# Attention's projection stage: key loads on two queues, constant rows by DMA, values amid the rows, output bias as a product

## The diff under test

- SyncE loads the keys of the first four combinations of pieces, ScalarE those of the last two. The helper `load_keys` does one combination, two transfers.
- ScalarE stores the pieces of batch 0's queries as soon as they are there; SyncE and ScalarE load three combinations of them each. SyncE stores the other batches' pieces.
- The six constant rows of `att_ks` come by one transfer from a constant; VectorE's two additions go.
- VectorE's order is changed: the values are made after batch 2's rows and ahead of batch 3's; queries 2 and 3 follow the weights' sums. TensorE makes the values after query 0 and their means after query 1. The four copies of the means become two.
- GpSimd's addition of bo to all residual rows goes. The product by Wo is followed, for each tile, by a product of a row of ones and bo into the same accumulator (one partition deep, 128 columns).

```diff
+    def load_keys(eng, c):
+        for hp in range(2):
+            row = (2 * c + hp) * DH
+            eng.dma_start(ks[row:row + DH, :, :, hp, :].rearrange("p b r k -> p (b r) k"),
+                          k_src[COMBOS[c][1], hp].rearrange("d b r k -> d b r k")).then_inc(k_in, 16)
...
@@ SyncE
+            sp.dma_start(ks[ROWS:MROWS].rearrange("p b r h k -> p (b r h k)").bitcast(U16), a["c_hp_rows"]).then_inc(k_in, 16)
             sp.wait_ge(kp_ready, 1)
             sp.dma_start(k_d.rearrange("i p t -> p i t"), kp[:]).then_inc(kp_out, 16)
             sp.wait_ge(kp_out, 16)
-            sp.wait_ge(zeroed, 1)
-            for c, (_, ki) in enumerate(COMBOS):
-                for hp in range(2):
...
-            for b in range(B):
+            sp.wait_ge(filled, 1)
+            for c in range(FIRST_BY_ACT):
+                load_keys(sp, c)
+            load_queries(sp, keep, 0, qp_first, range(NC // 2))
+            for b in range(1, B):
                 sp.wait_ge(qp_ready, b + 1)
                 sp.dma_start(q_d[b].rearrange("i p t -> p i t"), qp[:, b]).then_inc(qp_out, 16)
-                if b == 0:
-                    sp.wait_ge(qp_out, 16)
-                    load_queries(sp, keep, b)
-            sp.wait_ge(qp_out, 16 * B)
+            sp.wait_ge(qp_out, 16 * (B - 1))
@@ GpSimd
-            pool.wait_ge(xn_ready, B)
-            pool.wait_ge(w_in, 16 * N_W)
-            nc.gpsimd.tensor_tensor(x_res[:], x_res[:], bo[:].unsqueeze(1).broadcast_to([P, TILES, D]), ALU.add).then_inc(boxed, 1)
-            pool.wait_ge(boxed, 1)
@@ TensorE
+            turn(0)
+            query(0)
+            values()
+            turn(1)
+            query(1)
+            means()
+            for b in range(2, B):
+                turn(b)
+                query(b)
@@ ScalarE
+            turned(0)
+            query(0)
+            act.wait_ge(qp_ready, 1)
+            act.dma_start(q_d[0].rearrange("i p t -> p i t"), qp[:, 0]).then_inc(qp_first, 16)
+            act.wait_ge(kp_out, 16)
+            act.wait_ge(filled, 1)
+            for c in range(FIRST_BY_ACT, NC):
+                load_keys(act, c)
+            turned(1)
+            query(1)
+            load_queries(act, keep, 0, qp_first, range(NC // 2, NC))
+            for b in range(2, B):
+                turned(b)
+                query(b)
@@ VectorE
-            v.wait_ge(filled, 4)
-            for hp in range(2):
-                dst = ks[ROWS:MROWS, :, :, hp, :]
-                ins = nc.vector.tensor_scalar(dst, dst, hp_rows[ROWS:MROWS, hp:hp + 1], None, ALU.add)
...
+            rows(1)
+            normal(v, 1, xn, x_res).then_inc(xn_ready, 1)
+            query(0)
+            rows(2)
+            normal(v, 2, xn, x_res).then_inc(xn_ready, 1)
             v.wait_ge(filled, N_FILL)
             v.wait_ge(v_psum, 1)
...
             v.sem_inc(v_ready, 1)
+            rows(3)
+            normal(v, 3, xn, x_res).then_inc(xn_ready, 1)
+            query(1)
             v.wait_ge(bw_in, 16 * N_BW)
...
             v.sem_inc(wsum_ready, 1)
-            v.wait_ge(k_in, 16 * 2 * NC)
+            query(2)
+            query(3)
+            step(nc.vector.tensor_reduce(total[:], sums[:], AX.X, ALU.add))
+            settle()
+            v.sem_inc(total_ready, 1)
+            v.wait_ge(k_in, 16 * (2 * NC + 1))
@@ attend, TensorE
             def output(b):
                 pe.wait_ge(oT_ready, b + 1)
                 for t in range(NT):
-                    last = nc.tensor.matmul(ps_t[:, t * P:(t + 1) * P], oT[:, t * P:(t + 1) * P], wo[:], start=True, stop=True)
+                    nc.tensor.matmul(ps_t[:, t * P:(t + 1) * P], oT[:, t * P:(t + 1) * P], wo[:], start=True, stop=False)
+                    last = nc.tensor.matmul(ps_t[:, t * P:(t + 1) * P], ones[0:1, :], bo[:], start=False, stop=True)
                 last.then_inc(y_psum, 1)
```

More of the change, by code:

```diff
@@ L176, in project @@
     wv, bv = sb("wv", [DC, D]), sb("bv", [P, D])
-    bo = sb("bo", [P, D])
-    hp_rows = sb("hp_rows", [MROWS, 2])
     rem_mask = sb("rem_mask", [P, G])
@@ L200, in project @@
     filled, zeroed, boxed = sem("filled"), sem("zeroed"), sem("boxed")
-    N_W = 7
+    N_W = 6
     N_FILL = 7
@@ L208, in project @@
     wsum_ready, wsum_psum = sem("wsum_ready"), sem("wsum_psum")
+    qp_first = sem("qp_first")
+    FIRST_BY_ACT = 4
+    k_src = k_d.rearrange("i (r h d) (b k) -> i h d b r k", r=PR, h=2, b=B)
+    def load_keys(eng, c):
[3 more added lines that the diff above has]
+                          k_src[COMBOS[c][1], hp].rearrange("d b r k -> d b r k")).then_inc(k_in, 16)
     with nc.Block() as block:
@@ L220, in _ @@
                              (bq[:], a["L0_xattn_bq"].rearrange("(d o) -> d o", o=1)),
-                             (hp_rows[:], a["c_hp_rows"]), (rem_mask[:], a["c_rem_mask"]), (wv[:], a["L0_xattn_Wv"]),
+                             (rem_mask[:], a["c_rem_mask"]), (wv[:], a["L0_xattn_Wv"]),
                              (bv[:], a["L0_xattn_bv"].rearrange("(o d) -> o d", o=1).broadcast_to([P, D])),
-                             (bo[:], a["L0_xattn_bo"].rearrange("(o d) -> o d", o=1).broadcast_to([P, D]))):
+                             (keep["bo"][:], a["L0_xattn_bo"].rearrange("(o d) -> o d", o=1))):
                 sp.dma_start(dst, src).then_inc(w_in, 16)
@@ L239, in _ @@
             sp.wait_ge(kp_out, 16)
-            sp.wait_ge(zeroed, 1)
-            k_src = k_d.rearrange("i (r h d) (b k) -> i h d b r k", r=PR, h=2, b=B)
-            for c, (_, ki) in enumerate(COMBOS):
-                for hp in range(2):
-                    row = (2 * c + hp) * DH
-                    sp.dma_start(ks[row:row + DH, :, :, hp, :].rearrange("p b r k -> p (b r) k"),
-                                 k_src[ki, hp].rearrange("d b r k -> d b r k")).then_inc(k_in, 16)
-            for b in range(B):
+            sp.wait_ge(filled, 1)
[3 more added lines that the diff above has]
+            for b in range(1, B):
                 sp.wait_ge(qp_ready, b + 1)
                 sp.dma_start(q_d[b].rearrange("i p t -> p i t"), qp[:, b]).then_inc(qp_out, 16)
-                if b == 0:
-                    sp.wait_ge(qp_out, 16)
-                    load_queries(sp, keep, b)
-            sp.wait_ge(qp_out, 16 * B)
+            sp.wait_ge(qp_out, 16 * (B - 1))
         @block.gpsimd
         def _(pool):
-            for buf, value in ((ks[:].rearrange("p b r h k -> p (b r h k)").bitcast(I32), 0), (ones[:], 1.0), (per_kv[:], 1.0 / KV), (ctxT_rem[:], 0.0)):
+            for buf, value in ((ks[0:ROWS].rearrange("p b r h k -> p (b r h k)").bitcast(I32), 0), (ones[:], 1.0), (per_kv[:], 1.0 / KV), (ctxT_rem[:], 0.0)):
                 nc.gpsimd.memset(buf, value).then_inc(filled, 1)
@@ L290, in query, with turn @@
                 nc.tensor.matmul(ps_x[:, 2 + b % 2, :], wq[:], xnT[:, b, :], start=True, stop=True).then_inc(q_psum, 1)
-            pe.wait_ge(w_in, 16 * N_W)
-            for b in range(B):
+            def turn(b):
                 pe.wait_ge(xn_ready, b + 1)
@@ L299, in _, with values, means @@
                 last.then_inc(xT_psum, 1)
[L300 to L315, removed]
+            def values():
+                pe.wait_ge(cT_ready, 2)
+                for b in range(B):
+                    nc.tensor.matmul(ps_v[:, 0, b * D:(b + 1) * D], ctxT[:, b * KV:b * KV + KA], wv[:], start=True, stop=True)
+                    last = nc.tensor.matmul(ps_v[:, 1, b * D:(b + 1) * D], ctxT_rem[:, b, :], wv[:], start=True, stop=True)
+                last.then_inc(v_psum, 1)
+            def means():
+                pe.wait_ge(k_ready, 2)
+                pe.wait_ge(v_ready, 1)
+                for b in range(B):
+                    for k, (w, val) in enumerate(((per_kv, va), (per_kv, vr))):
+                        last = nc.tensor.matmul(ps_c[:, b // 2, (b % 2) * H * VW:(b % 2 + 1) * H * VW], w[:], val[:, b].rearrange("p h d -> p (h d)"),
+                                                start=(k == 0), stop=(k == 1))
+                last.then_inc(mean_psum, 1)
+            pe.wait_ge(w_in, 16 * N_W)
+            turn(0)
[7 more added lines that the diff above has]
+                query(b)
             pe.wait_ge(total_ready, 1)
@@ L334, in _, with turned @@
             act.wait_ge(bqs_ready, 1)
-            for b in range(B):
+            def turned(b):
                 act.wait_ge(xT_psum, b + 1)
                 nc.scalar.activation(xnT[:, b, :], ps_x[:, b % 2, :], ACT.Copy).then_inc(xnT_ready, 1)
-                if b != 1:
-                    query(max(b - 1, 0))
-            query(B - 1)
+            turned(0)
[12 more added lines that the diff above has]
+                query(b)
         @block.vector
@@ L363, in _ @@
             nc.vector.tensor_scalar(bqs[:], bq[:], SCALE, None, ALU.mult).then_inc(bqs_ready, 1)
-            v.wait_ge(filled, 4)
-            for hp in range(2):
-                dst = ks[ROWS:MROWS, :, :, hp, :]
```

(33 more changed lines are left out.)

## The program it belongs to

```python
def xattn(query, key_value, Wq, bq, Wk, bk, Wv, bv, Wo, bo):   # 16 heads of 8, 154 keys, 96 features
    q = (query @ Wq + bq).reshape(B, Nq, H, D).transpose(0, 2, 1, 3)
    k = (key_value @ Wk + bk).reshape(B, Nkv, H, D).transpose(0, 2, 1, 3)
    v = (key_value @ Wv + bv).reshape(B, Nkv, H, D).transpose(0, 2, 1, 3)
    attn = jnp.einsum('bhqd,bhkd->bhqk', q, k) * D ** -0.5
    attn = jax.nn.softmax(jnp.clip(attn, -CLAMP, CLAMP), axis=-1)
    attn = jnp.where(jnp.any(jnp.isnan(attn)), 1.0 / Nkv, attn)
    return jnp.einsum('bhqk,bhkd->bqhd', attn, v).reshape(B, Nq, Cq) @ Wo + bo

x = x + xattn(layernorm(x), ctx_768, ...)
x = x + fp4_feed_forward(layernorm(x), ...)      # unchanged
x = x + bitnet_attention(layernorm(x), ...)      # unchanged
x = x + experts(layernorm(x), ...)               # unchanged
```

## The kernel as it stood

| | us |
|---|---|
| median of 3 runs (600.46 to 601.6) | 601.07 |
| the profiled execution | 600.27 |
| span of its profile | 598.4 |
| PE busy | 448.0 |
| DVE busy | 400.8 |
| ACT busy | 250.9 |
| POOL busy | 180.0 |

### Profiler output for the unedited kernel

How to read it: one execution, slowest core, us unless ns; L and a number is a source line. 1 busy time by engine, 2 the same in 40 slices (tenths; PEclk the granted TensorE clock), 3 DMA queues, 4 the chain that set the end, 5 groups by cost and what they waited for, 6 DMA issues and landing times. The chain is left out here.

```text
span 598.4 us, 9056 instructions
## 1 busy us (share of the span) xinstructions
PE 448.0 (75%) x2602; PEld 297.9 (50%) x2602; DVE 400.8 (67%) x958; ACT 250.9 (42%) x564; POOL 180.0 (30%) x216
## 2 busy tenths in 40 slices
PE   3357687878888756988736597547997999999990
PEld 1135222333334333666614464135554999999960
DVE  5777667595878747998775656877874455445445
ACT  1234365656655423332244354661312555455420
POOL 4353572002024220222400300013006666674320
PEclk9985889999999857999556799658999999999997
DMA  7568900000000000000000000005931111111033
GB/s 200 92 94 165 134 1 2 3 2 3 0 5 10 2 1 0 2 0 2 0 0 1 1 2 0 0 1 145 343 75 41 44 43 47 44 42 33 22 95 118
DMA packets 34744, 27.11 MB, mean 45 GB/s; under 512 B 11212, under 2 KB 30231, under 8 KB 34709
## 3 DMA queue, kind: packets, MB, share of 16 engines
q1 hardware_dynamic: 31957, 21.98, 16.5%
q0 software_dynamic: 2752, 4.73, 3.1%
HBM read 20.25 MB, written 6.70 MB: 45 GB/s over the span
## 5 line engine op out<-in xcount | busy, mean ns | idle before, releaser
L2319 DVE TENSOR_TENSOR experts_hT<-experts_sg,experts_ps_u 128x512 f32<-128x512 f32 x39 | 26.8, 688 | 56.3 <-ACT experts_sg L2151 56.3
L2080 PE MATMUL experts_ps_g<-experts_xT,experts_c 128*128 128x128 f32 x312 | 60.5, 276 | 2.9 <-DVE experts_c L2312 1.6
L2081 PE MATMUL experts_ps_u<-experts_xT,experts_c 128*128 128x128 f32 x312 | 60.3, 275 | 0.0
L1976 POOL DMA_INDIRECT experts_x_in<-normal_tokens,experts_x_at x39 | 38.1, 978 | 49.2 <-DVE experts_x_at L2306 37.7
L975 ACT ACTIVATE attend_probs<-attend_ps_s 128x512 f32<-128x512 f32 x80 | 46.1, 595 | 12.5 <-PE attend_ps_s L790 8.0
L1981 POOL DMA_INDIRECT outputs_by_rank<-experts_y_sb,experts_y_at x39 | 39.2, 1006 | 36.0 <-ACT experts_y_sb L2156 19.0
L2080 PEld LDWEIGHTS experts_ps_g<-experts_xT,experts_c 128*128 128x128 f32 x312 | 47.3, 192 | 3.4 <-issue 1.8
L2081 PEld LDWEIGHTS experts_ps_u<-experts_xT,experts_c 128*128 128x128 f32 x312 | 47.4, 192 | 0.0
L952 ACT ACTIVATE attend_moved<-attend_ps_p 128x308 bf16<-128x308 f32 x71 | 29.5, 427 | 37.3 <-PE attend_ps_p L769 36.8
L2091 PE MATMUL experts_ps_y<-experts_c,experts_hT 128*128 128x128 f32 x312 | 43.2, 281 | 0.0
L769 PE MATMUL attend_ps_p<-att_ks,att_qs 96*128 (+1 forms) x112 | 33.6, 316 | 7.8 <-DVE attend_top L1034 5.0
(11 more groups left out here) (415 smaller groups left out, 1080.4 us busy)
## 6 DMA issues: line engine op xcount, KB each, us to landing
experts_w<-in_L_ffn_w_e SPq DMA_DIRECT2D x2, 2048.0 KB, 12.2
att_qs<-q_pieces SPq DMA_DIRECT2D x24, 128.0 KB, 6.8
experts_w<-in_L_ffn_w_e SPq DMA_DIRECT2D x8, 256.0 KB, 6.2
experts_back<-outputs_by_rank SPq DMA_DIRECT2D x8, 256.0 KB, 4.8
q_pieces<-project_qp SPq DMA_DIRECT2D x4, 384.0 KB, 6.3
all_x_res<-in_x SPq DMA_DIRECT2D x4, 256.0 KB, 3.8
normal_tokens<-experts_xn SPq DMA_DIRECT2D x4, 256.0 KB, 3.6
out<-all_x_res SPq DMA_DIRECT2D x4, 256.0 KB, 2.1
```

The source lines that it names most:

```text
L1976: nc.gpsimd.indirect_dma_start(x_in[:, r, :], None, x_d, bass.IndirectOffsetOnAxis(ap=x_at[:, s:s + 1], axis=0)).then_inc(tile_in[r], 16)
L2080: nc.tensor.matmul(ps_g[:, r % 2, c * P:(c + 1) * P], c1[:, k, c * P:(c + 1) * P], xT[:, k, :], start=True, stop=True)
L2081: last = nc.tensor.matmul(ps_u[:, r % 2, c * P:(c + 1) * P], c3[:, k, c * P:(c + 1) * P], xT[:, k, :], start=True, stop=True)
L2319: nc.vector.tensor_tensor(hT[:, r % R, :], sg[:, r % R, :], ps_u[:, r % 2, :], ALU.mult).then_inc(h_ready, 1)
```

## A guess before measuring

It took the projection stage to end when the last query pieces reach memory: 601.07 us, less 4.1 gained there, plus 3.1 for the added output products (1.6 in the loop, 1.5 in the last batch), gives 600.1 us, range 597.0 to 603.0.

## On the chip

Run time went up by 0.88%.

The changed kernel took 606.95 us (median of 20 executions, 601.8 to 610.16), the one before 600.6 us in as many (597.89 to 604.34): a ratio of 1.0088, 95% interval 1.0064 to 1.0112. It is slower, by about 5.3 us by the ratio (the two medians alone differ by 6.35).

The account below looks back on a forecast made before the run.

Parts of the forecast that it names:

- The end of the projection: Last query piece at about 41.5 us plus 6 us to land: stage ends near 47.5 instead of 51.6, gain 4.1 us.
- ScalarE's own issues: In the projection, ScalarE is held up by issuing four key loads, about 1.15 us each, 4.6 us for four.
- the feared stall: In the projection, ScalarE's issues stall on full DMA queues: last piece at 44 us, stage gains only 1.5 us.
- A second product of the same columns: In attend's output, each product gets a second: 1.05 us per loop batch, 2.07 us in the last at half speed.
- Half of it hidden in TensorE's idle time: In attend's loop, PE's short idle times hide half of the added products' 1.05 us: 1.6 us cost for three batches.
- The prediction's strongest way to a slower kernel: ScalarE's issues stall, the stage gains only 1.5 us, products cost their full 5.2 us: 604.8 us; chance of slower 0.25.

Follow-up runs that it names:

- the kernel with the product alone: The kernel before with only the bias product in attend and without GpSimd's addition of the bias, projection as before: 613.23 us, ratio 1.0202.

## Review

### Why the prediction was wrong

Forecast were 600.1 us with a range of 597.0 to 603.0; measured were 606.95 us against 600.6 before, ratio 1.0088.

The main cause of the slowdown is the output bias as a one-row product between products of 128 rows. The changed kernel without it took 594.1 us, 1.2% less than before (interval 0.8 to 1.6%), so the product costs 1.0088 / 0.9882 = 1.021, about 12 us (9 to 15 by the intervals of the two ratios), and turns a gain of 7 us into a loss of 5. Put into the kernel before in place of GpSimd's addition, it made that 2.0% slower (613.2 us against 602.2), though the projection there ended 4.0 us sooner.

- **The end of the projection: right in direction, too small in size.** The prediction had the last query piece at 41.5 us; it was there at 41.7. It then charged 6 us for the last store to land, as measured when three stores were issued together at 43.30. Issued one by one as the pieces came, the stage's end waited 2.2 us for the last. The gain was 7.4 us in the trace and 7.1 us in the timed kernel without the product, instead of 4.1; other traces of the same projection began `attend` between 43.8 and 45.8 us, 6.3 to 8.3 us earlier than before. The stores weren't the last thing the stage waited for, either: they were in at 50.9 us, and VectorE ended at 51.6. That the change also brought VectorE's end forward, to 43.8 us, was needed for the gain and stands in no term of the prediction. Part of the gain comes from what the change drops: with the projection as before, but with the bias as a product, so without GpSimd's addition of it and the 64 KB load, `attend` began at 48.1 us instead of 52.1. The prediction had said that this was already in its times; it had compared only the last pieces, which come at nearly the same time.
- **ScalarE's own issues: the feared stall didn't come.** Four key loads took it 3.85 us (4.6 forecast), and eight on SyncE 7.02 us.
- **"A second product of the same columns" costs the same again: this step failed.** A product was priced at 0.22 us at full clock, from four products in a row. Alternating between 128 rows and 1, each took 0.42 us, those by Wo too: the group of a batch grew from 0.9 to 3.4 us, in the last batch at half clock from 1.9 to 5.8 us. With the bias product made 128 rows deep, in the same order and into the same columns, the distance was 0.22 us again and the kernel took 596.9 us, ratio 0.9915 against before. With the four one-row products in front of the four others the distance was 0.22 us within either kind, and the kernel took 601.8 us. Each change between 1 and 128 rows costs about 0.2 us: a product is two records, 0.11 us apart; the first record behind a change starts 0.20 us after the one ahead of it, and the second 0.21 us later. Between 102 and 128 rows there is no such cost (0.22 us, as between two of 128). This fits the Trainium skill, "TensorEngine Tiling (Array Packing)", section Key Properties, by which a change of the tiling mode drains TensorE; that a product of one row runs in another mode than one of 128 rows is an inference, which no run here shows directly.
- **Half of it hidden in TensorE's idle time: not for the product as it was.** In the trace of a short execution the three loop batches lost 2.4, 2.3 and 1.6 us, most of what the groups grew by (2.3 to 2.6 us each), and the last one 3.3 of 3.9. For the 128-row product, which is what the sum had priced, the total was about right: its trace lost 0.9, 0.9 and nothing in the loop, 1.8 us where 1.6 were forecast, and by the medians the kernel was 596.9 - 594.1 = 2.8 us slower than without any product, where 3.1 were forecast. That the whole of it showed twice and none the third time is not the even half that the prediction had, and the intervals of the two ratios overlap, so the agreement may be luck in part.
- **The clock: not in the sum.** In short executions (602.9 us) TensorE had full clock through the loop of `attend`; in a long one (608.4 us) it fell to half within the first group of alternating products, for 6.8 us, and again with the last product of the second group, and that execution lost 8 us more in `attend` than the short one. This fits the median, which is 4 us above the profiled execution. The kernel with 128 rows, with as many products, stayed at full clock there in its one trace and within 595.3 to 598.1 us in ten executions. That the one-row products bring the fall about is argued from where it begins; the kernel before spreads over 6 us too, its executions of 604 us having a mean clock of 0.882 and those below 600 us 0.89 to 0.90, and none of the long ones was traced.
- **The slower side came by another way than the one named.** The prediction's strongest way to a slower kernel was a stall of ScalarE with the products at their full price, 5.2 us. Neither gives the result: the stall didn't occur, and the products cost about 12 us.

What stays open: why the clock falls there. The kernel with the one-row products in front of the others has only one change into them and one out of them in each batch, and its clock fell too in a 600.7 us execution (0.69 of full speed from 150 to 160 us), so the many changes aren't needed for it. More than that no run shows.

### What to carry to other kernels

Price a product by its neighbours as well as by its columns: a product of one row between products of 128 rows slowed both, to 0.42 us each from 0.22, and in the traces of longer executions the granted clock fell within such groups. A bias can be added at nearly the price of the columns when it is 128 rows deep (identity times the bias in all partitions), whereas one row deep it cost more than the addition on GpSimd that it replaced, even counting the 4 us that dropping that addition and its load won. When a change has parts in different stages, time each alone: here a gain of 1.2% was hidden behind a loss of 2.1%.

### What the runs showed of the hardware that was not expected

- Changing between 1 and 128 rows costs TensorE about 0.2 us per change at full clock (0.42 us from product to product instead of 0.22), and 0.72 instead of 0.43 us at half clock. Changing between 102 and 128 rows costs nothing (0.22 us).
- One-row products are as quick as 128-row ones in a row of their own kind (0.22 us from one to the next).
- The granted clock fell to half 2.4 us into a group of such alternating products (from 119.09 to 121.48 us in the kernel with the product alone), though TensorE had no idle time noted within the group; it was at half for 6.8 of the 10 us from 119 to 129 (0.66 granted).
- The stores of query pieces (384 KB each) took 5.7 to 7.3 us to land before, when three of four were issued together behind one another, and 2.6 to 7.3 us when SyncE issued three as the pieces came; the last of these was the quickest, and the stage's end waited 2.2 us for it.
- VectorE's four masks of the values (`att_vr`) took 4.78 us beside GpSimd's addition of the bias to all rows, and 0.91 us where GpSimd was idle then; in the changed kernel its normalizing of batch 1 took 3.40 us beside GpSimd's fills, against 1.11 us for the other batches.
